# Statistics with one input in PSUM, rows of maxima in two transfers, and batch 0's second group of queries and keys made between the first scores

**Profile.** How to read it: one execution, slowest core, us unless ns; L and a number is a source line. 1 busy time by engine, 2 the same in 40 slices (tenths; PEclk the granted TensorE clock), 3 DMA queues, 4 the chain that set the end, 5 groups by cost and what they waited for, 6 DMA issues and landing times.

```text
span 1581.8 us, 20664 instructions
## 1 busy us (share of the span) xinstructions
PE 1489.9 (94%) x7200; PEld 895.0 (57%) x7200; DVE 1123.4 (71%) x1905; ACT 749.6 (47%) x1372; POOL 1194.9 (76%) x552
## 2 busy tenths in 40 slices
PE   9789999999999998999999999999999999899678
PEld 6444454576545854568445765458555675457247
DVE  4787778767887777877777678777787777565243
ACT  2246454644455354644546444563546445463312
POOL 2289688977789587995879777895879958798804
PEclk9699899999999999999999999999999999999879
DMA  5313040211403022031402114030320313000100
GB/s 145 86 48 70 13 107 21 49 41 47 108 21 81 20 76 68 20 81 53 108 20 46 43 48 107 21 81 21 79 69 15 81 54 81 21 2 7 47 21 27
DMA packets 41000, 85.25 MB, mean 54 GB/s; under 512 B 11072, under 2 KB 21184, under 8 KB 40896
## 3 DMA queue, kind: packets, MB, share of 16 engines
q1 hardware_dynamic: 40896, 83.93, 21.0%
HBM read 18.29 MB, written 8.39 MB: 17 GB/s over the span
## 4 chain that ended last, share of the span: by engine, by line
PE 72%; DVE 12%; SPq 7%; issue 4%; DMA 2%; ACT 2%; POOL 1%; ACTq 0%; DVEq 0%; POOLq 0%
PE pv L557 14%; PE st L526 12%; PE work L603 12%; PE pv L535 10%; DVE mpart L888 8%; PE work L664 7%; SPq L372 5%; PE work L635 3%; PE work L671 3%; PE work L623 3%; PE st L518 2%; PE work L609 2%; SPq L455 2%; PE work L629 1%; PE rec L574 1%
## 5 line engine op out<-in xcount | busy, mean ns | idle before, releaser
L859 POOL TENSOR_TENSOR acc<-acc,probs 128x1024 f32<-128x1024 f32 x384 | 898.4, 2372 | 62.7 <-ACT probs L738 62.7
L738 ACT ACTIVATE probs<-st 128x512 f32<-128x512 f32 x1152 | 614.8, 602 | 483.8 <-PE st L526 348.2
L888 DVE TENSOR_REDUCE mpart<-work 128x1 f32<-128x512 f32 x1008 | 637.6, 681 | 163.2 <-PE work L603 161.7
L603 PE MATMUL work<-ks,qs 96*128 96x512 f32 x1008 | 415.3, 462 | 35.9 <-DVE mpart L888 22.3
L526 PE MATMUL st<-qs,ks 98*128 98x512 f32 x1024 | 404.3, 438 | 13.6 <-DMA qs<-mrow 6.8
L859 POOL TENSOR_TENSOR acc<-probs 128x1024 f32<-128x1024 f32 x64 | 150.8, 2373 | 202.6 <-ACT probs L738 202.5
L603 PEld LDWEIGHTS work<-ks,qs 96*128 96x128 f32 x1008 | 192.7, 195 | 192.7 <-DVE mpart L888 115.3
L526 PEld LDWEIGHTS st<-qs,ks 98*128 98x128 f32 x1024 | 195.5, 193 | 140.5 <-ACT probs L738 79.6
L535 PE MATMUL pv<-probs,vt 128*32 128x512 f32 x2048 | 248.8, 603 | 0.0
L557 PE MATMUL pv<-probs,l_vt 128*128 128x256 f32 x1024 | 236.2, 382 | 0.5 <-ACT raw L796 0.5
L557 PEld LDWEIGHTS pv<-probs,l_vt 128*128 128x128 f32 x1024 | 192.1, 190 | 35.0 <-ACT probs L738 5.9
(11 more groups left out here) (76 smaller groups left out, 982.0 us busy)
## 6 DMA issues: line engine op xcount, KB each, us to landing
qs<-part_hi SPq DMA_DIRECT2D x120, 128.0 KB, 2.4
ks<-part_hi SPq DMA_DIRECT2D x120, 128.0 KB, 2.4
xa<-in_x SPq DMA_DIRECT2D x16, 512.0 KB, 4.4
y<-in_x SPq DMA_DIRECT2D x8, 1024.0 KB, 5.6
out<-raw SPq DMA_DIRECT2D x32, 256.0 KB, 2.2
qs<-part_lo SPq DMA_DIRECT2D x60, 128.0 KB, 2.4
ks<-part_lo SPq DMA_DIRECT2D x60, 128.0 KB, 2.4
qs<-mrow SPq DMA_DIRECT2D x256, 2.0 KB
```

The lines of the kernel that those rows point to most:

```text
L603: last = mm(bank, qs[g][0:HI_HI_LO, j, t0:t0 + P], ks[g][0:HI_HI_LO, j, half * HALF:(half + 1) * HALF], start=True, stop=True)
L738: nc.scalar.activation(probs[:, n % PRING, half * HALF:(half + 1) * HALF], st[:, (2 * n + half) % ST_BANKS, :], ACT.Exp).then_inc(s_exp1 i ...
L859: pool.tensor_tensor(a, first, probs[:, n % PRING, :], ALU.add).then_inc(s_add0, 1)
L888: last = dve.reduce_max(mpart[:, 4 * j + tb, half:half + 1], bank, AX.X)
```

**Old kernel.**

- time, median of 3 runs: 1585.11 us (1583.94 to 1587.1)
- the profiled execution: 1583.6 us, span 1581.8 us
- TensorE matmul busy: 1489.9 us, 94%
- VectorE (DVE) busy: 1123.4 us, 71%
- ScalarE (ACT) busy: 749.6 us, 47%
- GpSimd (POOL) busy: 1194.9 us, 76%
- chain that ended last, by engine: PE 72%, DVE 12%, SPq 7%, issue 4%, DMA 2%
- maxima, line 888 (DVE): 1008 of 681 ns, 637.6 us
- POOL's sums, line 859: 448 of about 2.37 us

**Computes.**

```python
mu = g.mean(axis=-1, keepdims=True)
var = g.var(axis=-1, keepdims=True)
h = ((g - mu) * jax.lax.rsqrt(var + EPS)).reshape(B, C, T)
h = h * gn_w[:, None] + gn_b[:, None]
qkv = jnp.einsum('oc,bct->bot', qkv_w, h) + qkv_b[:, None]
...
w = jnp.einsum('bct,bcs->bts', q * scale, k * scale)
w = jax.nn.softmax(w.astype(jnp.float32), axis=-1).astype(q.dtype)
a = jnp.einsum('bts,bcs->bct', w, v).reshape(B, C, T)
out = jnp.einsum('oc,bct->bot', proj_w, a) + proj_b[:, None]
x = (xr + out).reshape(x.shape)
...
q = jnp.einsum('oc,bcn->bno', Wq, xf)
k = jnp.einsum('oc,bcn->bon', Wk, xf)
v = jnp.einsum('oc,bcn->bon', Wv, xf)
energy = jnp.einsum('bno,bom->bnm', q, k)
attn = jax.nn.softmax(energy, axis=-1)
out = jnp.einsum('bcj,bij->bci', v, attn)
return gamma.reshape(()) * out + x
```

**Patch.** There are four parts. The statistics' small operations keep one of their two inputs (or their output) in a PSUM bank rather than in SBUF. The rows of maxima of a chunk go out in two transfers rather than eight, for which the stacked queries `qs` are laid out by chunk first; the copies into that stack now write two pieces per row. Batch 0's second group of queries and keys (`QF`) is made at stops 7 and 8 of batch 0's slots rather than in the opening. Layer 1's split queries and keys go into the parts' buffers rather than into `h`. All tables of places are new as well (left out, but for two lines).

```diff
...
 STEADY = {
...
 FIRST = {
...
-    "norm": (26, 26, 26, 43, 52, 54, 64, 65, 84, 107, 107, 109),
+    "qf": (7, 7, 8, 8),
+    "norm": (24, 26, 28, 40, 47, 56, 58, 96, 104, 107, 110),
...
-NORM_STEPS = [("BN", 0), ("BN", 1), ("AGG",), ("G1",), ("G2",), ("NORM",), ("H", 0), ("H", 1)]
+NORM_STEPS = [("BN", 0), ("BN", 1), ("AGG",), ("G1",), ("G2",), ("H", 0), ("H", 1)]
...
-        plan[2] = qk[1] + [("VT", 0, 0), ("VT", 0, 1), ("PB",)]
+        plan[2] = [("VT", 0, 0), ("VT", 0, 1), ("PB",)]
...
         "maxima0": [("M0",) + e[3:] for e in chunk[0, 1][:early]],
...
-        qs = [sb(f"qs{g}", [P, GH, T], F32R) for g in range(GROUPS)]
+        qs = [sb(f"qs{g}", [P, 2, GH, HALF], F32R) for g in range(GROUPS)]
...
         def parts_of(kind, t, g):
 
-            if kind == "prologue" and g == 1:
+            if kind == "ahead":
                 return attn[:, t, :].bitcast(F32R), raw1[:, 2 * t:2 * t + 2, :, :].rearrange("p c m t -> p (c m t)").bitcast(F32R)
             return part_hi[:, t, :], part_lo[:, t, :]
 
         def split_no(t, g, n, kind, b):
 
             return 8 * (b + 1) + 4 * g + 2 * t + n
+
+        def head(stack, t, r, j):
+
+            rows = slice(CH * r, CH * (r + 1))
+            return (stack[rows, j, :] if t else stack[rows, :, j, :]).bitcast(F32)
+
+        def by_chunk(src, t, j):
+
+            part = src[CH * j:CH * (j + 1), :]
+            return part if t else part.rearrange("p (c x) -> p c x", c=2)
 
...
-                    eng.dma_start(stack[CH * r:CH * (r + 1), j, :].bitcast(F32),
-                                  src[CH * j:CH * (j + 1), :]).then_inc(s_stack[g], 16)
+                    eng.dma_start(head(stack, t, r, j), by_chunk(src, t, j)).then_inc(s_stack[g], 16)
...
@@ -413,9 +419,8 @@
                 wait_used(sp, ("T", g, c), kind, b)
                 for part in range(2):
                     r = HI_HI_LO + part
-                    for j in range(GH):
-                        dst = qs[g][r:r + 1, j, c * HALF:(c + 1) * HALF].bitcast(F32).rearrange("o (t x) -> o t x", x=P)
-                        sp.dma_start(dst, mrow[g][c][4 * j:4 * j + 4, part, :].bitcast(F32)).then_inc(s_mrow[g][c], 16)
+                    dst = qs[g][r:r + 1, c, :, :].bitcast(F32).rearrange("o j (t x) -> o (j t) x", x=P)
+                    sp.dma_start(dst, mrow[g][c][:, part, :].bitcast(F32)).then_inc(s_mrow[g][c], 16)
...
                     if kind != "first":
                         sp.wait_ge(s_st0, 2 * (L0_UNITS * (b - 1) + L0_UNITS))
                     for t in range(2):
-                        stack_rows(sp, 1, t, "prologue" if kind == "first" else "steady")
+                        if kind == "first":
+                            wait_used(sp, ("QF", t, 1, 1), kind, b)
+                        stack_rows(sp, 1, t, "ahead" if kind == "first" else "steady")
...
-                    hi, lo = h[:, 0, 0:HALF], h[:, 0, HALF:T]
+                    hi, lo = (a[:, 1, 0:HALF].bitcast(F32) for a in (part_hi, part_lo))
...
                 if i % 16 == half == 0:
-                    pe.wait_ge(s_mrow[g][c], 128 * b + 128)
+                    pe.wait_ge(s_mrow[g][c], 32 * b + 32)
                 j = 2 * pair + half
-                mm(bank, ks[g][0:ROWS, j, blk * P:(blk + 1) * P], qs[g][0:ROWS, j, c * HALF:(c + 1) * HALF],
+                mm(bank, ks[g][0:ROWS, j, blk * P:(blk + 1) * P], qs[g][0:ROWS, c, j, :],
...
-                    pe.wait_ge(s_stats, 6 * (b + 1) + 3)
+                    wait_used(pe, ("G1",), kind, b)
                     last = mm(bank[:, 0:KT], gavg[:, :], vpd[:, :], start=True, stop=True)
-                elif what == "QK":
+                elif what in ("QK", "QF"):
                     _, t, g, n = e
                     if (t, g, n) == (0, 0, 0):
...
-                    if e[2] == 1 and kind == "prologue":
-                        pass
-                    elif e[1] == 0 and e[2] == 1:
+                    if e[1] == 0 and e[2] == 1:
                         act.wait_ge(s_stack[0], 16 * STACK_DMAS * (b + 1))
                     elif e[1] == 0 and kind != "prologue":
                         act.wait_ge(s_stack[1], 16 * STACK_DMAS * (b + 1))
+                    elif e[1:3] == (1, 0) and kind == "steady":
+                        act.wait_ge(s_stack1, 192 * b)
                 elif e == ("VT", 1, 0) and kind != "first":
                     act.wait_ge(s_pv0, 32 * b)
+                elif e[0] == "QK1":
+                    act.wait_ge(s_stack[1], 16 * STACK_DMAS * min(b + 1, B))
                 act.wait_ge(s_w, w_base(kind, b) + i + 1)
-                if e[0] == "QK":
+                if e[0] in ("QK", "QF"):
                     _, t, g, n = e
-                    hi, _ = parts_of(kind, t, g)
+                    hi, _ = parts_of("ahead" if e[0] == "QF" else "steady", t, g)
                     nc.scalar.activation(hi[:, n * HALF:(n + 1) * HALF], bank, ACT.Identity,
                                          bias=qkbs[:, 2 * t + g:2 * t + g + 1]).then_inc(s_hi, 1)
                     return
...
                 elif what == "G1":
                     n = 6 * (b + 1)
                     dve.tensor_copy(mu[:, :], bank[:, 0:KT])
-                    dve.tensor_tensor(dev[:, :], mv[:, :, 0], bank[:, 0:KT], ALU.subtract).then_inc(s_wd, 1)
-                    wait_used(dve, e, kind, b)
-                    dve.tensor_tensor(dev2[:, :], dev[:, :], dev[:, :], ALU.mult).then_inc(s_stats, 1)
+                    off, sq = bank[:, KT:2 * KT], bank[:, 2 * KT:3 * KT]
+                    dve.tensor_tensor(off, mv[:, :, 0], bank[:, 0:KT], ALU.subtract)
+                    dve.tensor_tensor(dev[:, :], mv[:, :, 0], bank[:, 0:KT], ALU.subtract).then_inc(s_stats, 1)
                     dve.wait_ge(s_stats, n + 2)
-                    dve.tensor_tensor(vpd[:, :], dev2[:, :], mv[:, :, 1], ALU.add).then_inc(s_stats, 1)
-                    return
+                    dve.tensor_tensor(sq, off, dev[:, :], ALU.mult).then_inc(s_stats, 1)
+                    dve.wait_ge(s_stats, n + 3)
+                    last = dve.tensor_tensor(vpd[:, :], sq, mv[:, :, 1], ALU.add)
                 elif what == "G2":
-                    last = dve.tensor_scalar(var[:, :], bank[:, 0:KT], EPS, None, ALU.add)
+                    last = affine(bank, b)
                 last.then_inc(s_wd, 1)
 
-            def normalize(kind, b):
-
-                base = w_base(kind, b)
+            def affine(bank, b):
+
                 n = 6 * (b + 1)
-                wait_used(dve, ("G2",), kind, b)
-
-                k = (2 + 3 * NEWTON) * (b + 1)
-                dve.tensor_scalar(half[:, :], var[:, :].bitcast(I32), 1, None, ALU.logical_shift_right).then_inc(s_rsqrt, 1)
+                k = (3 + 3 * NEWTON) * (b + 1)
+                var, halves, vr, nvr, root, mua, mub = (bank[:, KT * c:KT * (c + 1)] for c in range(1, 8))
+                dve.tensor_scalar(var, bank[:, 0:KT], EPS, None, ALU.add).then_inc(s_rsqrt, 1)
                 dve.wait_ge(s_rsqrt, k + 1)
-                dve.tensor_scalar(rstd[:, :].bitcast(I32), half[:, :], -1.0, float(0x5F3759DF), ALU.mult,
+                dve.tensor_scalar(halves.bitcast(I32), var.bitcast(I32), 1, None, ALU.logical_shift_right).then_inc(s_rsqrt, 1)
+                dve.wait_ge(s_rsqrt, k + 2)
+                dve.tensor_scalar(rstd[:, :].bitcast(I32), halves.bitcast(I32), -1.0, float(0x5F3759DF), ALU.mult,
                                   ALU.add).then_inc(s_rsqrt, 1)
                 for i in range(NEWTON):
-                    dve.wait_ge(s_rsqrt, k + 2 + 3 * i)
-                    dve.scalar_tensor_tensor(dev[:, :], rstd[:, :], -0.5, rstd[:, :], ALU.mult, ALU.mult).then_inc(s_rsqrt, 1)
                     dve.wait_ge(s_rsqrt, k + 3 + 3 * i)
-                    dve.tensor_tensor(dev2[:, :], dev[:, :], var[:, :], ALU.mult).then_inc(s_rsqrt, 1)
+                    dve.tensor_tensor(vr, var, rstd[:, :], ALU.mult).then_inc(s_rsqrt, 1)
                     dve.wait_ge(s_rsqrt, k + 4 + 3 * i)
-                    dve.scalar_tensor_tensor(rstd[:, :], dev2[:, :], 1.5, rstd[:, :], ALU.add, ALU.mult).then_inc(s_rsqrt, 1)
-                dve.wait_ge(s_rsqrt, k + 2 + 3 * NEWTON)
-                dve.tensor_tensor(aff_a[:, :], rstd[:, :], gnw[:, :], ALU.mult).then_inc(s_stats, 1)
+                    dve.scalar_tensor_tensor(nvr, vr, -0.5, rstd[:, :], ALU.mult, ALU.mult).then_inc(s_rsqrt, 1)
+                    dve.wait_ge(s_rsqrt, k + 5 + 3 * i)
+                    dve.scalar_tensor_tensor(root if i == NEWTON - 1 else rstd[:, :], nvr, 1.5, rstd[:, :], ALU.add,
+                                             ALU.mult).then_inc(s_rsqrt, 1)
+                dve.wait_ge(s_rsqrt, k + 3 + 3 * NEWTON)
+                dve.tensor_tensor(mua, mu[:, :], root, ALU.mult).then_inc(s_stats, 1)
                 dve.wait_ge(s_stats, n + 4)
-                dve.tensor_tensor(mua[:, :], mu[:, :], aff_a[:, :], ALU.mult).then_inc(s_stats, 1)
```

(80 more changed lines are left out.)

**Estimate beforehand.** TensorE was taken to set the pace of the steady batches, with a serial chain in the opening. Savings of 3.6 and 6 us less a loss of 1 gave about minus 9 us: 1576 us, range 1566 to 1587.

**Outcome.** Run time went down by 2.5%.

The changed kernel takes 1543.89 us (median of 4, 1541.26 to 1546.49) where the kernel before takes 1584.53 us (median of 4): a ratio of 0.9745 with a 95% interval of 0.9717 to 0.9774, or 40.6 us less. The profiled execution has a span of 1539.4 us after 1581.8 us.

A forecast was written before the change was run, and what follows sets the result against it.

The forecast's parts named there:

- the statistics in PSUM: Tiny DVE operations with both inputs in SBUF stall; moving scratch values saves 3 us in batch 0 and 3 in the rest.
- the change acts mostly on the opening: Before TensorE is full a serial chain runs in the opening; most of the change's effect was expected there.
- only a part comes back: Of 12.8 us of DVE stalls and 17.5 us of TensorE waiting, 3 us return in batch 0, 3 in the rest.
- The places of the work: New places in all batches: nothing in the rows says they are better; plus or minus 6 us.
- The rows of maxima in two transfers: Before the first scores, six of eight issues of about 0.6 us go: minus 3.6 us; later batches show no such wait.
- Batch 0's second group between the first scores: DVE's opening maxima start some 5.8 us earlier, products return at about 7 us: net plus 1 us, at most minus 3.
- The feared 14 us for the products: Batch 0's moved products land while the clock is low, costing 14 us instead of 7; total near 1590 us.

The follow-up runs named there:

- run 5: Not a label: the words are from "a run 5 us slower", the traced run of the kernel before with statistics in PSUM alone, 1563.96 us; median 1558.75 us.

**Why the prediction was right or wrong.**

The prediction was faster by 9 us, 1576 us, with a range of 1566 to 1587; measured were 40.6 us less, 1543.89 us. The side was right and the size was not.

**The main cause of the gain is the statistics in PSUM, a term that the prediction had at 6 us.** Put alone into the kernel before, it brought the time from 1586.4 to 1558.75 us (ratio 0.9828, interval 0.9783 to 0.9874), 27.7 us of the 40.6. In the kernel before, an operation on two values per partition with both inputs in SBUF took 1.22 or 2.28 us when it met a running sum on GpSimd, and ended when that sum ended; with one operand in PSUM the like takes 0.14 to 0.17 us, beside a running sum too. With the scratch values put back into SBUF in the changed kernel, and all else kept, that kernel took 1609.23 us, 65 us more. The page "SBUF — State Buffer" of the Trainium skill, section "Who interferes with whom", says that a DVE instruction with two SBUF inputs contends with a GpSimd instruction that reads SBUF, and that the one that comes second blocks fully; the traces here agree, with 2.28 us for such an operation beside GpSimd's sums of about 2.34 us. The section adds that a scalar operation may contend in a mode that uses both ports; here an int32 shift from SBUF to SBUF took 2.23 us beside a sum, while a similar operation in a gap between sums took 0.17 us. Which mode it ran in no run here shows.

**The step that failed.** The prediction began with "the change acts mostly on the opening", as TensorE sets the pace of the steady batches. It had the mechanism of the stalls and two numbers for their price, 12.8 us on DVE's worst line and 17.5 us in which TensorE waited for DVE's maxima, and then wrote that "only a part comes back", 3 us in batch 0 and 3 in the rest. Nothing supported that share, and the premise did not hold: of the 42.4 us of span the opening gave 8.5 and the six steady batches 26.8. The 12.8 us are not spread over eight batches either; they are six operations of 2.29 us, one in each of the six steady batches. A second line, held in the same batches, has another 6.4 us, which the prediction left out:

```profile
L929 DVE TENSOR_TENSOR dev<-dev 128x2 f32<-128x2 f32 x8 | 7.6, 956 | 0.3
```

In the six steady batches, with this part alone, the wait for the maxima fell from 16.2 to 4.9 us, and the stage from 1102.8 to 1086.2 us, 16.6 us; TensorE's idle time in it fell from 33.4 to 21.5 us (length less busy time), 11.9 us, although a new wait of 4.6 us for the statistics' last operation came up. The rest was not in any wait: the products themselves became 4.7 us shorter in sum (1069.4 to 1064.7 us busy). In a batch of the kernel before the granted clock was 1.00 up to the end of TensorE's wait of 1.90 us, 0.64 to 0.65 over the next 4.8 us, and 1.00 again behind them; with the statistics in PSUM alone it was 1.00 over the like stretch. The products for layer 1's queries and keys, which stood right behind the stall, took 942 ns on average before and 605 ns with the statistics moved (19.1 and 11.6 us in sum):

```profile
L629 PE MATMUL work<-y,wqk 128*64 128x512 f32 x48 | 19.1, 942 | 0.0
```

is their row in the kernel before, over batches 1 to 6, and with the statistics in PSUM alone it is

```profile
L629 PE MATMUL work<-y,wqk 128*64 128x512 f32 x48 | 11.6, 605 | 0.0
```

So a DVE stall of 3.5 us was paid in idle time and again in slower products. In batch 0 the same part gave 6.1 us (155.0 to 148.9), twice the 3 us forecast; the operations held there were others (2.21 and 2.26 us, with 4.04 us of waiting behind them). That trace is of a run 5 us slower than the median of its kernel, so these stage figures are rather too small.

**The places of the work.** The prediction gave them plus or minus 6 us because no row that it had spoke for them. With the old table put back for the steady batches alone the kernel took 1555.34 us, 8 to 11 us more than the changed one, and these batches lost 11.7 us in the trace. A row of the trace before did speak for most of it:

```profile
PE work L603 <- DMA ks<-part_hi: 9.9, 6, 2.5
```

TensorE waited for the second group's stacked keys, which each steady batch copies with 24 DMA issues of about 0.6 us each; in the batch looked at they went from 582.95 to 598.8 us and the last copy landed 2.4 us later. That wait stayed at 10.1 us with the old table and is 2.2 us with the new one. The prediction did not use it. The end, batch 7 and the tail, took 262.8 us before, 263.7 with only the statistics moved, and 255.8 to 257.9 in every kernel with the new tables there and layer 1's parts in other buffers. Which of these two gave the 5 to 7 us is not shown; in the traces before and after, TensorE's wait for layer 1's stacked keys fell from 7.6 to 3.5 us there and its wait for a sum on GpSimd from 11.6 to 9.2. The gain depends on the statistics, too: with them in SBUF the changed kernel was slower than the kernel before (1609.23 against 1586.4 us), as four operations in a batch rather than two met a sum on GpSimd; whether that came from the new places or from the new order of the operations was not tried.

**The rows of maxima in two transfers.** Forecast 3.6 us; the trace has 6.1 us from the first issue to the landing before and 2.4 after, 3.7 us. This was right by the trace; it was not run alone.

**Batch 0's second group between the first scores.** The forecast was 1 us lost, net, or at best 3 gained. The forecast gain of 5.8 us in the opening was 4.9 us in the trace, and the products cost 6.95 us at their new place. Put back into the opening, they left the time where it was (1541.21 against 1543.89 us, intervals that overlap); by stages the opening then lost 5.0 us and batch 0 gained 8.5. So this move brought nothing that can be measured, as forecast. The feared 14 us for the products did not come: the granted clock was 1.00 over the 7.0 us in which they ran, after 0.50 in the 5.9 us before them. The prediction had only a mean of 0.78 over 20 us, which does not tell when the clock rises, so its 7 us came out by luck.

By the traced stages the sum is: statistics 22.7 us (16.6 in the steady batches, 6.1 in batch 0), the new places in the steady batches 10.2 (the rest of their 26.8), the end 7.0, the transfers 3.7, the first batch's new table 2.5, and the moved group a loss of 3.5, together 42.6 of 42.4 us of span. The transfers, the end and the first batch's table were not run alone; the table's 2.5 us are what is left of batch 0 when the other terms are taken out.

**What to carry to other kernels.**

Where GpSimd runs long sums from SBUF, look for tiny DVE operations whose mean is ten times that of their like: here each waited for the rest of a sum, and one operand in PSUM took that away (1757 to 159 ns). Price such a stall at what the engine behind it loses: the wait that the profile books on it, and then the products that run slower behind it at a lower granted clock. Here a wait of 16.2 us in the steady batches stood against a gain of 16.6 us in their length, 11.9 of idle time and 4.7 of shorter products. Choose the places of other work when such stalls are gone: the same new places stand in the changed kernel, 41 us faster than before, and in the one with its statistics in SBUF, 23 us slower.

**What the runs showed of the hardware that was not expected.**

- An int32 shift of two values per partition from SBUF to SBUF, with one input, was held as long as an operation with two inputs: 2098 ns on average over eight, 2.23 us in the batch shown, ending within 0.05 us of the sum on GpSimd. In batch 0 of the kernel before the like shift took 0.92 us, and ended within 0.05 us of a sum again; from PSUM to PSUM it took 168 ns on average.
- The sums on GpSimd hardly get longer by it: 2379 ns on average in the kernel with the most stalls, 2372 in the kernel before. DVE is the one that waits.
- Right behind a wait of 1.90 us the granted clock was 0.64 to 0.65 of full speed over 4.8 us, after 1.00 during the wait itself, so a part of them ran at the lower of its two levels (1.2 and 2.4 GHz), and the products behind that stall took 942 ns on average rather than 605.
